# Six-row statistics product for the joint keys and values, modulation on TensorE, own projections ahead of the foreign groups

**Profiler page.** How to read it: one execution, slowest core, us unless ns; L and a number is a source line. 1 busy time by engine, 2 the same in 40 slices (tenths; PEclk the granted TensorE clock), 3 DMA queues, 4 the chain that set the end, 5 groups by cost and what they waited for, 6 DMA issues and landing times. The chain is left out here.

```text
span 377.0 us, 5691 instructions; the slowest of 8 cores (369.5 to 377.0 us)
## 1 busy us (share of the span) xinstructions
PE 323.1 (86%) x1827; PEld 267.5 (71%) x1827; DVE 287.8 (76%) x731; ACT 214.7 (57%) x442; POOL 151.5 (40%) x110
## 2 busy tenths in 40 slices
PE   0339877695698989999999999999989789999995
PEld 0339856483477968888888888888868568778884
DVE  3584877655355789988997799979986668898984
ACT  1661252150649667687577958788856343853410
POOL 0070499949800018757266534855647000000000
PEclk9999989899599999999999999999989699999999
DMA  7990726923300083280205333333333009544001
GB/s 207 311 339 35 231 105 171 312 96 111 114 1 0 2 251 130 84 282 16 78 2 194 114 113 113 113 113 111 112 114 111 0 16 327 218 156 178 0 2 56
DMA packets 11644, 47.48 MB, mean 126 GB/s; under 512 B 1120, under 2 KB 3168, under 8 KB 7904
## 3 DMA queue, kind: packets, MB, share of 16 engines
q1 hardware_dynamic: 10464, 42.93, 34.4%
q10 hardware_dynamic: 1152, 4.19, 3.2%
HBM read 46.60 MB, written 0.52 MB: 125 GB/s over the span
## 5 line engine op out<-in xcount | busy, mean ns | idle before, releaser
L136 POOL TENSOR_TENSOR w_lo<-w_raw,w_hi 128x1024 fp32r<-128x1024 f32 (+1 forms) x36 | 81.7, 2288 | 31.1 <-ACT w_hi L124 31.1
L882 PE MATMUL side<-w_hi,hT_hi 128*128 128x512 f32 (+2 forms) x136 | 40.5, 424 | 13.4 <-POOL w_lo L136 6.4
L124 ACT ACTIVATE w_hi<-w_raw 128x1024 fp32r<-128x1024 f32 (+1 forms) x40 | 38.5, 1006 | 14.8 <-DMA w_raw<-wq 9.6
L797 ACT ACTIVATE prob<-prob,negmax 128x256 f32<-128x256 f32 (+1 forms) x60 | 33.4, 560 | 14.2 <-DVE negmax L1399 14.2
L882 PEld LDWEIGHTS side<-w_hi,hT_hi 128*128 128x128 f32 x136 | 25.0, 209 | 18.6 <-issue 7.7
L553 POOL TENSOR_TENSOR k_tok<-rope_parts 128x512 f32<-128x512 f32 (+1 forms) x12 | 15.1, 1256 | 55.3 <-DVE rope_parts L1212 55.3
L882 PE MATMUL side<-w_lo,hT_hi 128*128 128x512 f32 (+2 forms) x136 | 36.7, 396 | 0.0
L882 PE MATMUL side<-w_hi,hT_lo 128*128 128x512 f32 (+2 forms) x136 | 34.9, 380 | 1.8 <-DVE hT_lo L1299 1.8
L1399 DVE CUSTOM_DVE_ANT_0 prob<-ps_s,mask_sb 128x256 f32<-128x256 f32 (+1 forms) x60 | 26.9, 486 | 10.4 <-PE ps_s L1049 10.4
L756 ACT ACTIVATE pt_hi<-ps_p 128x512 fp32r<-128x512 f32 (+2 forms) x44 | 21.4, 522 | 16.2 <-PE ps_p L1069 16.2
L882 PEld LDWEIGHTS side<-w_lo,hT_hi 128*128 128x128 f32 x136 | 27.3, 209 | 4.6
(11 more groups left out here) (275 smaller groups left out, 855.1 us busy)
## 6 DMA issues: line engine op xcount, KB each, us to landing
xg<-x_groups SPq DMA_DIRECT2D x16, 256.0 KB, 7.6
w_raw<-wo SPq DMA_DIRECT2D x4, 1024.0 KB, 5.0
x_raw<-x_turned SPq DMA_DIRECT2D x3, 1024.0 KB, 7.2
w_raw<-wq SPq DMA_DIRECT2D x3, 1024.0 KB, 5.8
w_raw<-wk SPq DMA_DIRECT2D x3, 1024.0 KB, 9.2
w_raw<-wv SPq DMA_DIRECT2D x3, 1024.0 KB, 6.5
w_late_raw<-wd SPq DMA_DIRECT2D x3, 1024.0 KB, 6.3
w_mod<-wmod SPq DMA_DIRECT2D x4, 512.0 KB, 10.1
```

Source lines behind the costliest of these rows:

```text
L124: self.nc.scalar.activation(self.parts(u)[0][:, part, 0:n], raw[:, part, 0:n], ACT.Copy).then_inc(self.hi_done, 1)
L136: self.nc.gpsimd.tensor_tensor(self.parts(u)[1][:, part, 0:n], self.raw_place(u)[0][:, part, 0:n], f32(self.parts(u)[0][:, part, 0:n]), AL ...
L797: nc.scalar.activation(row, row, ACT.Exp, bias=negmax[:, c:c + 1], scale=-1.0, accum_out=den[:, c:c + 1]).then_inc(exped, 1)
L882: last = nc.tensor.matmul(out, left[a][:, c, left_cols], right[b][:, c, right_cols], start=(k == 0), stop=(k == 3 * n_chunks - 1))
```

**Starting point.**

| what | us |
|---|---|
| time, median of 3 runs (range) | 377.31 (376.42 to 379.05) |
| the profiled execution, its own time | 378.86 |
| span of its slowest core (core 1) | 377.0 |
| TensorE busy (share of the span) | 323.1 (86%) |
| VectorE busy | 287.8 (76%) |
| ScalarE busy | 214.7 (57%) |
| GpSimd busy | 151.5 (40%) |
| TensorE busy in 0 to 24 / 24 to 38 / 38 to 54 | 4.4 / 12.2 / 11.9 |
| TensorE busy in 54 to 72 / 72 to 95 / 95 to 120 | 13.9 / 15.6 / 21.1 |
| TensorE busy in 120 to 160 | 38.6 |

**Reference program.**

```python
mod = (_silu(c) @ wmod).reshape(1, 6, 1, -1)
sa, ca, ga, sb, cb, gb = (mod[:, i] for i in range(6))
h = _layernorm(x) * (1 + ca) + sa
# q, k, v of h; rope on q and k; heads 0..29 local, 30 and 31 global
x = x + ga * attention(h, Wq, Wk, Wv, Wo, bo)
h = _layernorm(x) * (1 + cb) + sb
x = x + gb * ffn(h, w_gate, w_up, w_down)   # 2 of 4 kept in the hidden layer
```

**Change tried.** The joint weights are only scaled by `1 + ca` for the foreign rows. What the layer norm subtracts and the shift adds come from one product with a depth of six: a unit U makes, once, six rows of `-(W scaled summed)` and `W times shift` with their low parts; each foreign tile gives six columns (mean and std, their high and low parts), which are turned on TensorE, and one matmul more per tile adds both. The product is then std times what is wanted; 1/std goes into the rope tables (four ScalarE instructions a group) for the keys and into the copy out of PSUM for the values. GpSimd's three rope products of each foreign unit go to VectorE, and GpSimd keeps one sum. The first two modulation vectors, eight VectorE reductions before, are 32 matmuls of one column. Units M and B are gone. Q0 and the three units of K0 stand ahead of the foreign groups; x is loaded in whole groups, and the loads of Q0, K0, V0, K1, Q1 come earlier, since the joint weights have a buffer of their own and the mask comes between groups 2 and 3.

```diff
-BEFORE = ([("T", 0, c) for c in range(HC)] + [("G", 0, 0), ("M",), ("H", 0), ("B",), ("H", 1), ("G", 1, 0), ("G", 1, 1), ("QT",), ("KT", 0),
-          ("Q", 0, 0), ("Q", 0, 1), ("KT", 1), ("G", 2, 0), ("G", 2, 1), ("K", 0, 0), ("KT", 2), ("G", 3, 0), ("G", 3, 1)])
-G_LEAD = [("S", 0, 3), ("K", 0, 1), ("S", 0, 0), ("S", 0, 1), ("K", 0, 2), ("KT", 3), ("S", 0, 2), ("S", 1, 3), ("V", 0, 0), ("S", 1, 0),
-          ("S", 1, 1), ("V", 0, 1), ("S", 1, 2), ("V", 0, 2)]
+BEFORE = [("C",), ("H", 0), ("H", 1), ("G", 0, 0), ("U",), ("Q", 0, 0), ("Q", 0, 1), ("K", 0, 0), ("K", 0, 1), ("QT",), ("KT", 0), ("K", 0, 2),
+          ("G", 1, 0), ("G", 1, 1), ("G", 2, 0), ("KT", 1), ("G", 2, 1), ("G", 3, 0), ("KT", 2), ("G", 3, 1)]
+G_LEAD = [("S", 0, 3), ("S", 0, 0), ("V", 0, 0), ("S", 0, 1), ("KT", 3), ("S", 1, 3), ("S", 0, 2), ("V", 0, 1), ("S", 1, 0), ("S", 1, 1),
+          ("S", 1, 2), ("V", 0, 2)]
...
@@ TensorE: a foreign unit @@
-                            last = three_passes(out[:, t * 2 * P:(t + 1) * 2 * P], (xT_hi, xT_lo), (wc_hi, wc_lo), HC, slice(i * P, (i + 1) * P), slice(0, 2 * P))
+                            three_passes(part, (xT_hi, xT_lo), (wc_hi, wc_lo), HC, slice(i * P, (i + 1) * P), slice(0, 2 * P), more=True)
+                            pe.wait_ge(rows_ready, 1)
+                            pe.wait_ge(moments_copied, k)
+                            last = nc.tensor.matmul(part, momentsT[0:6, i * P:(i + 1) * P], joint_rows[0:6, :], start=False, stop=True)
...
+                def turn_moments(k):
+                    pe.wait_ge(moments_step, 2 * k)
+                    pe.wait_ge(t_read, k)
+                    for i in range(GT):
+                        last = nc.tensor.transpose(moments_bank(k)[0:6, i * P:(i + 1) * P], f32(moments[:, i, :, :].rearrange("p a r -> p (a r)")), ident[:, :])
...
+                def modulation(c):
...
+                    for j in range(2):
+                        for m in range(HC):
+                            last = nc.tensor.matmul(mod_banks[c][:, 2 * c + j:2 * c + j + 1], w_mod[:, c, j, m, :], c_cols_sb[:, m:m + 1], start=(m == 0), stop=(m == HC - 1))
...
@@ ScalarE's list, from the first foreign group on @@
+                w.high(act, "V0", (side_done, last_use("V0")))
+                scaled_tables(1)
+                moments_copy(1)
+                side(("G", 1, 0))
+                side(("G", 1, 1))
+                rows_high(2)
+                deviations(2)
+                scaled_tables(2)
+                moments_copy(2)
+                w.high(act, "K1", (side_done, last_use("K1")), (0,))
+                side(("G", 2, 0))
+                side(("KT", 1))
+                side(("G", 2, 1))
+                rows_high(3)
+                deviations(3)
+                scaled_tables(3)
+                moments_copy(3)
+                w.high(act, "K1", halves=(1,))
+                side(("G", 3, 0))
+                side(("KT", 2))
+                side(("G", 3, 1))
+                w.high(act, "Q1", (side_done, last_use("Q1")))
...
@@ GpSimd: gone from the foreign units @@
-                    nc.gpsimd.tensor_tensor(roped, keys, cos, ALU.mult)
-                    nc.gpsimd.tensor_tensor(turned[:, :, :, 0:half], keys[:, :, :, half:D], sin[:, :, :, 0:half], ALU.mult)
-                    nc.gpsimd.tensor_tensor(turned[:, :, :, half:D], keys[:, :, :, 0:half], sin[:, :, :, half:D], ALU.mult).then_inc(kg_step, 1)
...
@@ VectorE's list @@
+                side(("K", 0, 2))
+                side(("G", 1, 0))
+                group_stats(2)
+                side(("G", 1, 1))
+                rows_low(2)
+                group_factors(2)
+                side(("G", 2, 0))
+                side(("KT", 1))
+                group_stats(3)
+                side(("G", 2, 1))
+                rows_low(3)
+                group_factors(3)
```

More of the change, by code:

```diff
@@ L96, in raw_place @@
             return self.late_raw[:, i % LATE_RING], self.late_loaded[i % LATE_RING], 16 * (i // LATE_RING + 1)
-        i = STREAM.index(u)
-        loads = sum(len(self.sources[v]) for v in STREAM[i % RAW_RING:i + 1:RAW_RING])
+        if u == "G":
+            return self.joint_raw, self.joint_loaded, 16
+        i = RAW_STREAM.index(u)
+        loads = sum(len(self.sources[v]) for v in RAW_STREAM[i % RAW_RING:i + 1:RAW_RING])
         return self.raw[:, i % RAW_RING], self.loaded[i % RAW_RING], 16 * loads
@@ L137, in low, with low_on_vector @@
                                          f32(self.parts(u)[0][:, part, 0:n]), ALU.subtract).then_inc(self.lo_done, 1)
-    def low_on_vector(self, dve, u):
+    def low_on_vector(self, dve, u, halves=(0, 1)):
         i, n = STREAM.index(u), unit_cols(u)
-        for h in range(2):
+        for h in halves:
             part = slice(2 * h, 2 * h + 2)
@@ L172 @@
 G_TURNS = 16
-G_EXPS_IN_LEAD = {("S", 0, 2): [(0, 0, ch) for ch in range(4)], ("V", 0, 0): [(1, 0, ch) for ch in range(4)], ("S", 1, 2): [(0, 1, 0), (0, 1, 1)]}
+G_EXPS_IN_LEAD = {("S", 0, 2): [(0, 0, ch) for ch in range(4)], ("V", 0, 1): [(1, 0, ch) for ch in range(4)], ("S", 1, 2): [(0, 1, 0), (0, 1, 1)]}
 G_EXP_AFTER = {0: (0, 1, 2), 1: (0, 1, 3), 2: (1, 1, 0), 4: (1, 1, 1), 6: (1, 1, 2), 8: (1, 1, 3)}
@@ L280, with stage_attention @@
     PAIR_SPLITS[_j], _queue = _queue[:_n], _queue[_n:]
[L282 to L287, removed]
+ON_VECTOR = ["G", "g1"] + [u for units in LATE.values() for u in units]
+LOADED_LATE = ON_VECTOR[2 + RAW_RING:]
+RAW_STREAM = [u for u in STREAM[1:] if u not in LOADED_LATE]
 def octet_heads(o):
     return min(8, LOCAL_HEADS - 8 * o)
-def stage_attention(nc, hold, wmod, x_groups, x_turned, c_rep, rope_first, rope_rest, masks, bo_rep, w, modc, ident, own):
+def stage_attention(nc, hold, wmod, wmod_first, x_groups, x_turned, c_cols, rope_first, rope_rest, masks, bo_rep, w, modc, ident, own):
     with ExitStack() as keep:
@@ L319, in stage_attention @@
         eps = sb("eps", [P, 1], F32, hold)
+        c_cols_sb = sb("c_cols_sb", [P, HC], F32, hold)
+        one_more = sb("one_more", [P, 2], F32, hold)
+        low_rows = sb("low_rows", [P, 2], F32, hold)
+        mod_cols = sb("mod_cols", [P, HC, 2, 3], F32, hold)
+        moments = sb("moments", [P, GT, 2, 3], F32R, hold)
         g_least = sb("g_least", [P, OWN, 2, 4], F32, hold)
@@ L327, in stage_attention @@
         with ExitStack() as early:
[L328 to L331, removed]
+            w_mod = sb("w_mod", [P, HC, 2, HC, P], F32, early)
+            silu_wide = sb("silu_wide", [P, HC, P], F32, early)
+        with ExitStack() as early:
+            sb("below_xg_odd", [P, OWN + LT, OCT], F32, early)
+            xg_odd = sb("xg_odd", [P, GT, HID], F32, early)
+            momentsT = sb("momentsT", [P, GT * P], F32R, early)
+            joint_hi = sb("joint_hi", [P, 2 * P], F32R, early)
+            joint_low = sb("joint_low", [P, 2 * P], F32, early)
         q_tok = [sb("q_tok0", [P, OWN, OCT], F32, hold)]
@@ L476, in load_x @@
                 def load_x(k):
[L477 to L485, removed]
+                    if k == 1:
+                        sp.wait_ge(side_done, NUMBER["H", 1] + 1)
+                    elif k == 2:
+                        sp.wait_ge(t_done, HC)
+                    elif k == 3:
+                        sp.wait_ge(stats_done, 2 * GT * 2)
+                    sp.dma_start((xg_odd if k % 2 else xg_even)[:, :, :], x_groups[k, :, :, :]).then_inc(x_loaded[k], 16)
                 def load_x_turned(k):
@@ L566, in rows_low @@
                     nc.gpsimd.tensor_tensor(xT_lo[:, 2:4, :], x_raw[:, 2:4, :], f32(xT_hi[:, 2:4, :]), ALU.subtract).then_inc(x_low_pool, 1)
[L568 to L581, removed]
-                    nc.gpsimd.tensor_tensor(roped, keys, cos, ALU.mult)
-                    nc.gpsimd.tensor_tensor(turned[:, :, :, 0:half], keys[:, :, :, half:D], sin[:, :, :, 0:half], ALU.mult)
-                    nc.gpsimd.tensor_tensor(turned[:, :, :, half:D], keys[:, :, :, 0:half], sin[:, :, :, half:D], ALU.mult).then_inc(kg_step, 1)
-                    pool.wait_ge(kg_step, n + 1)
-                    nc.gpsimd.tensor_tensor(out, out, kg_turn[:, :, :], ALU.add).then_inc(kg_done, 1)
                 pool.memset(eps[:, :], EPS).then_inc(eps_ready, 1)
                 pool.memset(ident[:, :], 0.0).then_inc(ident_ready, 1)
+                pool.memset(one_more[:, 0:1], 0.0)
+                pool.memset(one_more[:, 1:2], 1.0).then_inc(one_ready, 1)
                 pool.wait_ge(ident_ready, 1)
@@ L715, in _ @@
-                act.wait_ge(c_loaded, 16)
-                nc.scalar.activation(silu_c[:, :], silu_c[:, :], ACT.Silu).then_inc(silu_ready, 1)
-                normalize()
-                for u in BEFORE:
-                    side(u)
-                    if u in (("T", 0, 1), ("T", 0, 2)):
-                        w.high(act, "G", halves=(u[2] - 1,))
+                act.wait_ge(eps_ready, 1)
+                nc.scalar.activation(std[:, 0:1], eps[:, 0:1], ACT.Silu)
```

(167 more changed lines are left out.)

352 lines of the change are left out of this document (166 added, 186 removed).

**Outcome.** Slower: a run takes 5.8% more time than it did.

The changed kernel takes 399.1 us (median of 4, 399.03 to 400.53) against 377.21 us before (median of 4, 376.42 to 379.05): a ratio of 1.0582, 95% interval 1.0537 to 1.0627. It is 21.9 us slower; 364 us had been forecast. Ratios and their intervals are taken over fast runs alone. The profiled execution's slowest core is core 5; in that of the kernel before it was core 1.

A forecast was written before the change was run, and what follows sets the result against it. No single engine was taken to bound the first 120 us; the early stage's chain to the first turned weights decided. Removed waits and work, less new VectorE work and K1's wait, netted about 13 us: 377.3 - 13 = 364 us, range 355 to 372.

The forecast's parts named there:

- the modulation on TensorE: Early stage: own heads start some 3 to 4 us earlier, as the modulation leaves VectorE; no TensorE cost stated.
- The copy of K1 in ScalarE's list: Foreign groups: ScalarE waits for K1 ahead of the second group, priced at 3 to 5 us.
- the way to the other side: Foreign groups: interlocking in-order lists cost 6 us more each, 18 us eats the 13, giving 382 us; slower by over 1%: 0.04.
- The tight engine: Foreign groups: VectorE becomes tight, with statistics of about 3.4 us per group, split rows, two rope units and six columns.
- the stage ahead of 120 us: Up to 120 us: time taken out of the early stage moves everything behind it forward by nearly as much.
- the waits for GpSimd's low weights: Early stage: TensorE's 6.4 us of waits mostly go, as Q0 and K0 are loaded and split ahead.
- the last keys: Before the first exponential: TensorE's 6.5 us idle for the last foreign group's late-split keys goes with the new load order.
- 12 us lie between the first exponential and the turned weights: End of the early stage: the first turned weights of the global heads follow the first exponential by 12.5 us.
- the forecast had 13: Early stage: first exponential near 88 us instead of 100.9, so the lead ends about 13 us earlier.

**Why the prediction was wrong.**

The kernel became 21.9 us slower because three things that the change brings sit in a row on the path through the first 137 us, and the prediction priced the first too low, left the second out of its sum and had the sign of the third wrong: it booked the modulation on TensorE as a gain and put its cost there at nothing. Ahead of the first turned weights of the global heads the changed kernel loses 23.3 us; behind them it loses nothing.

- **The copy of K1 in ScalarE's list (priced at 3 to 5 us, worth 7.6).** Here ScalarE stands 11.24 us at the split of K1, a weight whose first product comes some 60 us later (split from 91.5 us on, used at 154.9), while the copies of foreign group 2, the statistics of group 3 behind them in VectorE's list, and TensorE's new statistics product wait. Either edit alone, the split later (391.5 us) or the load earlier (391.6 us, from 399.1), takes it back. The step that failed is the price of this wait, 3 to 5 us, for which the prediction named no row. Before, the statistics gated only VectorE's own scaling step; now they gate TensorE.
- **The order of loads and statistics (named only in the way to the other side, not in the sum; worth 6.2 us).** x of groups 2 and 3 stands in the load list behind the turned rows, which wait for a buffer, though its own buffer is long free, and the statistics stand behind the rope of the unit before. With both put first the time fell from 391.5 to 385.3 us. The two edits were run together, so their shares aren't known.
- **The modulation on TensorE (booked as a gain of 3 to 4 us, in truth the largest loss).** The step read "the own heads start some 3 to 4 us earlier, as the modulation leaves VectorE". They start at 28.5 us where the first projection had started at 23.2 (averages over the cores: 27.1 and 22.6). Each of the 32 one-column matmuls loads a full 128x128 block of fp32 weights, two records of 0.22 us, 13.9 us in all on the slowest core. Half of it stands ahead of the transposes of group 0, which start at 18.0 us though their rows are ready at 13.2, and half behind them, straight on the path. With 24 of the 32 left out the time fell from 1.0214 to 0.9884 of the kernel before, 12.4 us, and the own heads started at 19.5 us on average, 3.1 us sooner than the first projection before: the gain of 3 to 4 us was real, and the cost that outweighed it was missing. Another 3.0 us on average came with the later start: VectorE's subtraction for the second half of the low joint weights fell on one of GpSimd's, and TensorE waited 3.4 to 3.9 us for it on every core; with 24 of the 32 left out it waited 4.6 us on one core and 0.2 us or nothing on the others. The prediction gave this part no rows at all. The transposes in the trace of the kernel before (from 13.51 us on, 8 records in 1.94 us for 4 matmuls of 128x128 weights, 0.24 us each) carried the price.
- **The tight engine.** The prediction has VectorE as the tight engine among the foreign groups, and the last foreign unit ending near 79 us and the first exponential near 88. VectorE was busy for 33.7 of the 66 us from 54 to 120 us, and waited 14.6 us in one piece for ScalarE's copy; the last foreign unit ended at 114.3 us and the first exponential came at 124.6. It is the waits of the lists on each other that set these groups, not VectorE's work.
- **What was right.** That the stage ahead of 120 us decides and passes through to the end: 23.3 us there, 21.9 us in the time. That the waits for GpSimd's low weights (6.4 us) and for the last keys (6.5 us) would go: 0 and 0.9 us. That 12 us lie between the first exponential and the turned weights: 12.1. The strongest way to the other side was named as lists that interlock, at 6 us for each foreign group and 382 us; the two waits were 10.6 and 14.6 us, and a chance of 0.04 was far too low for a mechanism that the new lists spelled out. Even that way ended 17 us short of 399.1; it too had the modulation as a gain.

The main cause, then, is shared: 13.8 us of in-order lists (7.6 + 6.2), and 12.4 us for three quarters of the modulation on TensorE; with all three taken away the rest of the change is 1.2% faster than before (interval 0.5 to 1.9%), 4.4 us, where the forecast had 13, with one caution: a quarter of the modulation was still in it and three quarters of that sum were left out. The steps were taken one on top of another; what the modulation costs with the lists as they were in the change wasn't tried. What is left between the foreign groups, two waits of 6.2 us, is neither the order of K0 (putting two of its units between the groups: 385.3 us, unchanged) nor the statistic columns (made one unit earlier: ratio 1.0241 against 1.0214, no difference, and the wait goes over to GpSimd's part of the row split at 5.7 us), but, as these traces show it, the split of the next rows, which begins only when the group before has ended, as there is one buffer. A second buffer wasn't tried.

**What to carry to other kernels.**

When a value starts to gate the busiest engine, walk back through every in-order list that makes it, the list of loads included, and ask of each entry ahead of it what that entry waits for; one early piece of prefetch work stops the list as surely as real work. A product with one moving column is priced by its weight load, not by its arithmetic (here 0.22 us a record with one column and 0.24 with 128): look for a row with the same stationary shape and type. Sequence x before the operands that wait for a buffer, and look at where two engines' long elementwise pieces will fall on each other once the start moves.

**What the runs showed of the hardware.**

In these traces a VectorE instruction with both inputs in SBUF is held up while GpSimd is at one of its own. VectorE's subtraction of 128x768 took 3.09 us beside GpSimd's split of Q0 (all of the modulation, core 0), and 0.95 us where it got through first (a quarter of the modulation, core 0); there GpSimd's two halves took 5.93 us instead of 4.87. A product of 128x256 with one input in PSUM took 0.41 us with GpSimd idle (at 40.7 us of the changed kernel) and 0.41 us beside a split of GpSimd (at 48.9 us). The difference that makes the low part of the statistic columns has 8 elements a partition; VectorE in the run with x and its statistics put first (core 7), and then twice in the run with the columns made one unit earlier as well (core 1):

```profile
71.95 2.19 DVE L1279 TENSOR_TENSOR moments<-mv,moments 128x8 fp32r<-128x8 f32 x1
```

```profile
64.90 0.66 DVE L1279 TENSOR_TENSOR moments<-mv,moments 128x8 fp32r<-128x8 f32 x1
...
81.69 0.17 DVE L1279 TENSOR_TENSOR moments<-mv,moments 128x8 fp32r<-128x8 f32 x1
```

In the first, GpSimd's subtraction of 2.34 us began at 71.78 and both ended near 74.1; in the second GpSimd was at a sum of 0.74 us from 64.80, and both ended near 65.5; in the third, where it took 0.17 us, GpSimd was idle. The Trainium skill, "SBUF — State Buffer", section "SBUF: two separate sides", says that VectorE and GpSimd share one pair of ports, that a VectorE instruction with two SBUF inputs needs it against a GpSimd instruction that reads SBUF, and that the one that comes second is blocked for the whole of the other's instruction. By that rule, the trace agrees: 3.09 us against 0.95, and 2.19 us against 0.17 for 8 elements.

TensorE's granted clock is 0.72 of full speed on average in 72 to 95 us and 0.72 in 95 to 120 us of the changed kernel, where the two long waits lie, and 0.97 and 0.82 before. The levels are 1.2 and 2.4 GHz, so the mean is a mix of both; in the group after the second wait four matmuls of 128x256 took 1.05 us, and 0.63 to 0.64 us from 109.1 us on.

Less clear is the start. The weight loads of the column matmuls come with two lengths, 333 ns and 192 ns (they overlap: 16 take 3.54 and 2.08 us in all), and the cores differ in when they change over: core 6 does its third set of 16 records in 1.95 us, core 5 in 3.41, and the own heads start at 25.3 and 28.5 us. Four of the eight cores keep the long loads to the end of the column matmuls. The granted clock reads 1.00 on cores 5 and 6 while these matmuls run (0.99 on core 6 from 24 to 25 us), then falls to 0.50 on core 6 from 25 to 28 us and stays at 1.00 on core 5, so these rows don't show what separates them. That stays open.
